# Per-group expert picks inside the attention stage, rows scattered to a region per expert, and expert tiles loaded by SyncE

## The diff under test

- The route stage is gone. In each attention step the batch that left attention 1 to 5 steps ago gets its second layer norm, transpose and logits; its transpose goes out of the same PSUM bank and copy as the attention sums. Steps go on to B + 10 (before B + 5).
- Every 8 (later 4) batches form a group. VectorE picks the two largest logits of a group in 16 small instructions spread over three steps; TensorE counts with two bf16 matmuls; each pick gets a slot in a region of its expert in DRAM (a region can hold all tokens).
- GpSimd scatters the normalized rows of each batch twice, once per choice, with two extra numbers behind each row (where its result goes, and its first slot). Eleven steps behind a group they are due; the last group is scattered after the steps. Padding rows of each region are filled by SyncE.
- Behind the steps VectorE makes tables of 72 entries: the expert of a tile and where it starts.
- ScalarE makes the high weights in four parts in the last steps, VectorE the low ones (before, ScalarE in one and GpSimd in two instructions in route). Down weights and biases are loaded by SyncE near the end of the attention (before, by GpSimd, the biases in route).
- In the expert stage SyncE loads a tile with a plain DMA from a register address; GpSimd only scatters results. VectorE forms the result index of a tile in one small instruction. The stage is unrolled over all tiles (before, 15 rounds of a loop of 4).
- Combine computes the two weights of a token (exponentials and all) first, and reads both rows of a token in one packet.

```diff
+PICKS = (range(0, 8), range(8, 16), range(16, 20), range(20, 24), range(24, 28), range(28, 32))
...
-                STEPS = range(B + 5)
+                STEPS = range(B + 10)
+                SCATTER = {}
+                for batches in PICKS[:-1]:
+                    each = 1 if batches[-1] < 20 else 2
+                    for i, b in enumerate(batches):
+                        SCATTER.setdefault(batches[-1] + 11 + i // each, []).append(b)
...
+                        sp.wait_ge(table, 1)
+                        for e in range(EXPERTS):
+                            at = sp.value_load(pad_at[0:1, e:e + 1], min_val=0, max_val=EXPERTS * REGION - P)
+                            sp.dma_start(sorted_rows[layer][bass.ds(at, P), :], pad_rows[P * e:P * e + P, :]).then_inc(pads_in, 16)
+                        sp.wait_ge(pads_in, 16 * EXPERTS)
...
+                        def deviation_after(k):
+                            pool.wait_ge(moments2, k + 1)
+                            nc.gpsimd.tensor_scalar(moments[:, k, 1:2], moments[:, k, 1:2], 1.0, EPS, ALU.mult, ALU.add).then_inc(eps2, 1)
+                            pool.wait_ge(eps2, k + 1)
+                            nc.gpsimd.tensor_tensor(moments[:, k, 1:2], moments[:, k, 1:2], minus_half[:, 0:1], ALU.pow).then_inc(rstd2, 1)
+                        def scatter(b):
+                            g = [b in batches for batches in PICKS].index(True)
+                            if b == PICKS[g][0]:
+                                pool.wait_ge(picking, PICK_OPS * g + PICK_OPS)
+                            for choice in range(2):
+                                pool.indirect_dma_start(sorted_rows[layer], bass.IndirectOffsetOnAxis(IDX[:, choice, b:b + 1], 0),
+                                                        XN2[:, b, :], None).then_inc(scattered, 16)
...
+                            for b in SCATTER.get(n, ()):
+                                scatter(b)
+
+                        for b in PICKS[-1]:
+                            scatter(b)
+                        pool.wait_ge(scattered, 16 * 2 * B)
...
+                        def transpose_tokens_after(k):
+                            pe.wait_ge(xn2_ready, k + 1)
+                            nc.tensor.transpose(bank_o[:, 2 * P:3 * P], XN2[:, k, 0:D], ident[:]).then_inc(xt2_done, 1)
+                        def logits(k):
+                            pe.wait_ge(os_ready, k + 4)
...
+                            nc.tensor.matmul(bank_x[:, 3 * P:3 * P + EXPERTS], OS[:, (k + 7) % 2, 2, :], gate[:],
+                                             start=True, stop=True).then_inc(out_done, 1)
...
+                            if is_batch(n - 7):
+                                transpose_tokens_after(n - 7)
...
+                            if is_batch(n - 7):
+                                logits(n - 7)
+                            if group_at(n, 9) is not None:
+                                rank(group_at(n, 9))
...
+                        def statistics_after(k):
+                            dve.wait_ge(x_done, k + 1)
+                            V.bn_stats(stats[:, k, :], X[:, k, :]).then_inc(stats2, 1)
+                        def moments_after(k):
+                            dve.wait_ge(stats2, k + 1)
+                            V.bn_aggr(moments[:, k, :], stats[:, k, :]).then_inc(moments2, 1)
+                        def normalize_after(k):
+                            dve.wait_ge(rstd2, k + 1)
...
+                            V.tensor_scalar(XN2[:, k, 0:D], X[:, k, :], moments[:, k, 0:1], moments[:, k, 1:2],
+                                            ALU.subtract, ALU.mult).then_inc(xn2_ready, 1)
...
-        def route(layer, gate, gate_b, w_high, w_low, dw, bias, gate_in, gu_in, params_read, low_ready):
...
-                    for n in range(-2, 8):
-                        step(n, n % 4)
-                    with engine.Fori(0, (S - 12) // 4) as j:
-                        for r in range(4):
-                            step(4 * j + 8 + r, r)
-                    for n in range(S - 4, S + 2):
-                        step(n, n % 4)
+                    for n in range(-2, S + 2):
+                        step(n, n % 4)
...
+                    @block.sync
+                    def _(sp):
+                        for n in range(S):
+                            at = sp.value_load(start_of[0:1, n:n + 1], min_val=0, max_val=EXPERTS * REGION + EXPERTS * P - P)
+                            need(sp, t_done, n - 3)
+                            need(sp, index_ready, n - 3)
+                            sp.dma_start(XG[:, n % 4, :], sorted_rows[layer][bass.ds(at, P), :]).then_inc(xg_in[n % 4], 16)
...
-                        def gather(n):
-
-                            need(pool, t_done, n - 3)
-                            pool.indirect_dma_start(XG[:, n % 4, :], None, xn_rows,
-                                                    bass.IndirectOffsetOnAxis(index[:, 0, n:n + 1], 0)).then_inc(xg_in[n % 4], 16)
...
+                                row = XG[:, (r + 2) % 4, :]
+                                nc.vector.tensor_scalar(index[:, n + 2:n + 3], row[:, D + 1:D + 2], my_slot[:, n + 2:n + 3], row[:, D:D + 1],
+                                                        ALU.not_equal, ALU.add).then_inc(index_ready, 1)
```

More of the change, by code:

```diff
@@ L144, in attention, with routing_constants, tokens @@
-        def attention(layer, gate, gate_b, w_low, dw, gate_in, gu_in, params_read):
+        def routing_constants(pool):
+            tables = ((1, SUBTILES, 0, 0), (P, B, 0, 0), (2 * P, B, 0, 2), (REGION, EXPERTS, 0, 0),
+                      (2 * P, 2 * EXPERTS, TRASH, 2), (1, 1, 0, 1))
+            parts, at = [], 0
+            for stride, size, base, by_partition in tables:
+                parts.append(counts_i[:, at:at + size])
+                nc.gpsimd.iota(parts[-1], [[stride, size]], base=base, channel_multiplier=by_partition).then_inc(drawn, 1)
+                at += size
+            nc.gpsimd.memset(not_earlier[:], -1.0).then_inc(drawn, 1)
+            nc.gpsimd.memset(ones_16[:], 1.0)
+            nc.gpsimd.memset(keep[:], 1.0).then_inc(drawn, 1)
+            nc.gpsimd.memset(keep_4[:], 1.0).then_inc(drawn, 1)
+            nc.gpsimd.memset(XN2[:, B - 2 * EXPERTS:B, :], 0.0).then_inc(drawn, 1)
+            pool.wait_ge(drawn, len(tables) + 4)
+            nc.gpsimd.affine_select(out=not_earlier[:], in_=not_earlier[:], compare_op=ALU.is_ge, fill=0.0,
+                                    base=0, pattern=[[-1, P]], channel_multiplier=1)
+            nc.gpsimd.memset(keep[:, :, 0:1], 0.0)
+            nc.gpsimd.memset(keep_4[:, :, 0:1], 0.0)
+            nc.gpsimd.tensor_copy(count[:], parts[0])
+            nc.gpsimd.tensor_copy(edge[:], parts[1])
+            nc.gpsimd.tensor_copy(first_slot[:], parts[3])
+            nc.gpsimd.tensor_copy(count_p[:], parts[5])
+            pad = XN2[:, B - 2 * EXPERTS:B, :]
+            nc.gpsimd.memset(pad[:, :, D + 1:D + 2], -1.0)
+            nc.gpsimd.tensor_copy(pad[:, :, D:D + 1], parts[4].unsqueeze(2)).then_inc(spread, 1)
+            def tokens():
+                pool.wait_ge(pads_out, 48)
+                nc.gpsimd.tensor_copy(XN2[:, :, D:D + 1], parts[2].unsqueeze(2)).then_inc(spread, 1)
+            return tokens
@@ L146, in attention @@
+        def attention(layer, gate, gate_b, w_low, w_high, bias, dw, split, gate_in, gu_in, params_read, low_ready):
             tag = f"L{layer}"
@@ L213, in attention, with group_at @@
                 wk_ready, wq_ready, wo_in = sem("wk_ready"), sem("wq_ready"), sem("wo_in")
+                moments2, eps2, rstd2, xn2_ready, xt2_done = sem("moments2"), sem("eps2"), sem("rstd2"), sem("xn2_ready"), sem("xt2_done")
+                stats2, picking, ranked, carry_set = sem("stats2"), sem("picking"), sem("ranked"), sem("carry_set")
+                scattered, table, high_ready = scatters[layer], sem("table"), sem("high_ready")
+                tables_ready, pads_in = sem("tables_ready"), sem("pads_in")
                 NORM = (slice(0, CHUNK), slice(CHUNK, 2 * CHUNK), slice(2 * CHUNK, 5 * CHUNK), slice(5 * CHUNK, B))
-                STEPS = range(B + 5)
+                STEPS = range(B + 10)
+                PICK_OPS = 16
+                def group_at(n, lag):
+                    for g, batches in enumerate(PICKS):
+                        if n == batches[-1] + lag:
+                            return g
+                    return None
+                SCATTER = {}
[3 more added lines that the diff above has]
+                        SCATTER.setdefault(batches[-1] + 11 + i // each, []).append(b)
                 def is_batch(n):
@@ L732, in _ @@
                                                 RD[:, n % 2, :].unsqueeze(2).to_broadcast([P, HEADS, HD]), ALU.mult).then_inc(on_ready, 1)
+                            else:
+                                if one:
+                                    one.without_first()
+                                if two:
```

(43 more changed lines are left out.)

641 lines of the change are left out of this document (312 added, 329 removed).

## The program it belongs to

```python
x = x + _xattn(_layernorm(x), ctx, ctx, Wq, bq, Wk, bk, Wv, bv, Wo, bo)
...
xf = _layernorm(x).reshape(4096, 128)
scores = softmax(xf @ gate_w.T + gate_b)
top_w, top_idx = top_k(scores, 2)
top_w = top_w / top_w.sum(-1, keepdims=True)
for e in range(8):
    h = silu((xf @ gw[e].T + gb[e]) * (xf @ uw[e].T + ub[e]))   # layer 0
    # layer 1: h = silu(xf @ w1[e].T) * (xf @ w3[e].T)
    y += comb[:, e] * (h @ dw[e].T + db[e])
x = x + y
```

## Baseline

| | us |
|---|---|
| median of 3 runs | 1058.86 |
| range of the runs | 1058.17 to 1399.01 |
| the profiled execution | 1059.06 |
| its span in the profile | 1057.2 |
| TensorE busy | 775.0 (73%) |
| VectorE busy | 611.6 (58%) |
| GpSimd busy | 520.3 (49%) |
| ScalarE busy | 475.8 (45%) |

### One profiled run, no edit

One profiled execution on the slowest core, in us unless ns is written; L12 is line 12 of the kernel. 1 busy time (PEld: TensorE's weight loads), 2 busy tenths in 40 slices (PEclk: granted clock), 3 DMA queues, 4 the chain that ended last, 5 costly groups with the idle time before them and its releaser, 6 DMA issues. The chain is left out here.

```text
span 1057.2 us, 20892 instructions
## 1 busy us (share of the span) xinstructions
PE 775.0 (73%) x5870; PEld 567.9 (54%) x5871; DVE 611.6 (58%) x1363; ACT 475.8 (45%) x1210; POOL 520.3 (49%) x512
## 2 busy tenths in 40 slices
PE   4899999944149999999425999999470387777770
PEld 2455555543139898899312555555270375666650
DVE  6566666565966666666387566667449722222225
ACT  2265666612115555555332555666230144444443
POOL 5344333132567667667233253431134767777760
PEclk8599999955559999999755898999755689999995
DMA  6555756360001111111343455564020011111117
GB/s 198 164 150 175 222 175 180 91 207 0 0 18 47 45 47 47 47 45 47 94 143 122 132 174 144 170 182 140 3 80 0 11 46 50 52 50 52 51 49 238
DMA packets 88081, 102.73 MB, mean 97 GB/s; under 512 B 11125, under 2 KB 62645, under 8 KB 87889
## 3 DMA queue, kind: packets, MB, share of 16 engines
q1 hardware_dynamic: 75840, 71.49, 23.0%
q0 software_dynamic: 11600, 30.43, 9.3%
q10 hardware_dynamic: 576, 0.00, 0.0%
HBM read 60.43 MB, written 40.89 MB: 96 GB/s over the span
## 5 line engine op out<-in xcount | busy, mean ns | idle before, releaser
L683 DVE TENSOR_REDUCE MX_L<-bank 128x4 f32<-128x512 f32 x256 | 164.3, 683 | 78.7 <-PE bank L428 75.4
L593 ACT ACTIVATE E_L<-bank 128x512 f32<-128x512 f32 x256 | 138.9, 595 | 88.6 <-PE bank L442 88.0
L1097 POOL DMA_INDIRECT results<-Y_F,index x144 | 142.0, 986 | 73.2 <-ACT Y_F L1180 46.9
L1092 POOL DMA_INDIRECT XG_F<-xn_rows,index x144 | 141.8, 985 | 44.0 <-issue 30.5
L1147 PE MATMUL bank<-dw_L,HT_F 102*128 (+2 forms) x864 | 128.2, 284 | 19.4 <-issue 15.7
L1147 PEld LDWEIGHTS bank<-dw_L,HT_F 102*128 102x128 f32 (+2 forms) x864 | 108.1, 191 | 38.4 <-issue 35.6
L1132 PE MATMUL bank<-w_high_L,XH_F 128*128 x288 | 106.4, 370 | 22.5 <-issue 18.0
L1204 DVE TENSOR_TENSOR XL_F<-bank,XH_F 128x128 fp32r<-128x128 f32 x144 | 41.2, 286 | 137.7 <-ACT XH_F L1169 137.7
L364 POOL TENSOR_TENSOR XB_L<-X,bo_L 128x128 f32<-128x128 f32 x64 | 29.3, 458 | 163.3 <-DVE X L740 163.1
L1169 ACT ACTIVATE XH_F<-bank 128x128 fp32r<-128x128 f32 x144 | 39.9, 277 | 140.2 <-PE bank L1138 139.5
L442 PE MATMUL bank<-QD_L,KC_L 97*128 97x512 f32 x256 | 98.2, 466 | 0.6 <-issue 0.4
(11 more groups left out here) (187 smaller groups left out, 1469.5 us busy)
## 6 DMA issues: line engine op xcount, KB each, us to landing
KC_L<-k_rows_L SPq DMA_DIRECT2D x16, 768.0 KB, 5.7
QD_L<-q_rows_L SPq DMA_DIRECT2D x128, 96.0 KB
k_rows_L<-KH_L SPq DMA_DIRECT2D x32, 256.0 KB, 4.1
q_rows_L<-QH_L SPq DMA_DIRECT2D x32, 256.0 KB, 3.1
R_C<-results SPq DMA_DIRECT2D x16, 512.0 KB, 6.0
k_rows_L<-KL_L SPq DMA_DIRECT2D x16, 256.0 KB, 5.1
q_rows_L<-QL_L SPq DMA_DIRECT2D x16, 256.0 KB, 3.4
xn_rows<-XN_R SPq DMA_DIRECT2D x16, 256.0 KB, 2.5
```

The costliest lines, as they stand in the source:

```text
L593: nc.scalar.activation(E[:, g, :, :], by_head(bank_st[g % 2][:]), ACT.Exp, scale=scale).then_inc(exp_done, 1)
L683: V.tensor_reduce(MX[:, n % 2, QUADS * g:QUADS * g + QUADS], by_head(bank_s[g % 2][:]), AX_X, ALU.max, negate=True).then_inc(max_done, 1)
L1092: pool.indirect_dma_start(XG[:, n % 4, :], None, xn_rows, bass.IndirectOffsetOnAxis(index[:, 0, n:n + 1], 0)).then_inc(xg_in[n % 4], 16)
L1097: pool.indirect_dma_start(results, bass.IndirectOffsetOnAxis(index[:, 1, n:n + 1], 0), Y[:, n % 4, :], None).then_inc(y_out[n % 4], 16)
```

## A guess before measuring

TensorE was taken to bound attention and layer 0's experts, GpSimd's indirect DMAs layer 1's experts. From 1059 us, 72 (route net of attention), 5 and 36 (experts) come off: 946, predicted 945 us, between 892 and 1005.

## Timing with the edit

Slower: a run takes 3.3% more time than it did.

The changed kernel is slower: 1095.03 us median (1084.43 to 1116.98) beside 1058.51 us of the kernel before, a ratio of 1.0334 with a 95% interval of 1.0293 to 1.0376. Its profiled execution took 1097.34 us with a span of 1095.6 us; the span before was 1057.2 us. The forecast was 945 us. One run of each kernel (1116.98 us, and 1399.01 us of the kernel before) lies over 1.5% above that kernel's fastest and is left out of the ratio.

A forecast was written before the change was run, and what follows sets the result against it.

The forecast's parts named there:

- Attention gives back 0.6 us per step, 20 us per layer.: Attention: transpose and logits add 0.4 us to TensorE, layer norm and picks 1.2 us to VectorE per step; cost 20 us per layer.
- The step before: Attention before the change: each step was taken as 6.5 us, with VectorE busy about 4.5 us of it.
- VectorE comes near its limit.: Attention: layer norm and picks add about 1.2 us per step to VectorE's 4.5 of 6.5 us, bringing it near its limit.
- Route's 88 us shrink to 32, 56 us removed per layer.: Last attention output to first expert matmul: nearly all of route is hidden, a scatter tail leaves about 32 us.
- Experts of layer 1 win 36 us, TensorE paces at 2.0 us a tile.: Layer 1 experts: without the gather, GpSimd's 2.5 us a tile becomes TensorE's 2.0 us; 0.5 us times 72 tiles.
- Experts of layer 0 win 5 us at most.: Layer 0 experts: bound by TensorE, 117.8 of 120 us busy, so the loop's end gives 5 us at most.
- Combine stays even.: Combine: no change in time, since its new weights chain runs under the first load.
- The strongest way to slower: Attention: scatters and extra VectorE work pace it, 2.5 us more per step, 160 us, about 1066 to 1080 us; slower 0.03.

## Afterwards

### Why the prediction was wrong

The main cause of the slower time is TensorE's clock in the two attention stages. The new layer norm of a finished batch is a chain of VectorE, GpSimd and VectorE again, and a TensorE transpose in the middle of each attention step waits for its end. TensorE stood there 22 times in layer 0's attention, 31 us in all and up to 3.1 us at a time. Among such stands its clock went to and fro between 2.4 and 1.2 GHz. At 1.2 GHz steps 17 and 18 of layer 0 took 9.7 us each; they had taken 5.7 and 4.9 us before the change. From first to last output the attentions went from 156 to 239 us and from 156 to 251 us. Adding some 430 useless matmuls a layer in those stands, with no cause of a stand taken away, kept the clock up (0.91 and 0.93 instead of 0.75 and 0.68), brought the two steps to 6.8 and 5.7 us and made the program 73 us faster, 1021.8 us. TensorE's own matmuls then kept it busy for 165 and 159 us (193 and 187 us less 28 us of useless ones) instead of 202 and 219 us: 38 and 60 us of the 83 and 94 us lost are the same work at the lower clock. These are busy times with modelled ends, so an estimate. Net, the two attentions won 27 and 43 us.

The clock is not all of it. Of layer 0's 83 us, 15 us arose in the last five steps, which went from 14.8 to 29.9 us (12 us in layer 1). There GpSimd was busy, or issuing, practically all the time with 18 row scatters of 1.28 us and the roots behind them, and TensorE waited. With all scatters moved behind the attention these five steps took 17.8 us. In the 26 steps ahead of them TensorE's idle time grew by 20 us and its busy time by 48 us.

What holds the chain up ahead of the last five steps is first GpSimd's 3.6 us split_heads, once in four batches. It does so in two ways: GpSimd takes the root only behind it, and VectorE's TENSOR_SCALAR over SBUF is held while it runs (2.40 us instead of 0.34, ending with it). With the order alone mended, on both engines, the runs took 1055.6 to 1095.4 us (median 1081.9), and the hold stood where the late root had been. With split_heads cut in four instructions besides, they took 986.4 to 1003.9 us, one outlier apart (median 1002.4). The Trainium skill, SBUF — State Buffer, section "Who interferes with whom", says that a VectorE copy or tensor_scalar in its two-port mode and a GpSimd instruction exclude each other over shared ports for a whole instruction, and that an instruction with one SBUF input outside that mode is free of it. The traces agree: 2.40 us for the one, and a bn_stats at 282 to 289 ns in all 50 cases where it was put into the kernel before, at a place where a TENSOR_SCALAR took up to 1.67 us.

Point by point:

- "Attention gives back 0.6 us per step, 20 us per layer." This is the step that failed. It priced the new work as engine time at an unchanged clock. As that the price was right: in the kernel with the order mended and split_heads cut, the steps at full clock were 0.50 and 0.61 us longer than the same steps before. The layers lost 83 and 94 us. Left out were three terms. One is the waits that the in-order TensorE would meet, some 20 us of idle time in layer 0 ahead of the last five steps. The second is the clock that fell among them: in the same steps TensorE was busy 48 us longer, of which the new work accounts for about 9 (26 steps at 0.35 us) and the lower clock for some 39, an estimate that fits the 38 us won back by the useless matmuls. The third is the 15 us of the last five steps behind GpSimd's scatters. The page shows the clock in a line of its own.
- The step before was put at 6.5 us; it was 5.0 us (155.7 us in 31 steps). This widened the room that VectorE and GpSimd seemed to have.
- "VectorE comes near its limit." It was busy 137 of 239 us, and 4.4 and 4.5 us of the 14th and 27th steps (5.7 and 5.5 us at full clock). Not a limit.
- "Route's 88 us shrink to 32, 56 us removed per layer." The mechanism held, the size was off in layer 0: 96 to 64 us there, 91 to 39 us in layer 1. (The 88 us were counted from 221.8 us, the last output lies at 214.0 us.) Of layer 0's shortfall, 21.6 us are the down weights: with that load cut in 96 and 7 partitions alone the gap was 42.4 us and the program 1080.6 us. The forecast had not priced the move of this load from four DMAs of GpSimd in steps 22 to 28 of the attention, which landed in 5.4 to 6.5 us, to one of SyncE in step 35, which took some 70 us. Why 39 and 42 us remain and not 32 was not taken apart.
- "Experts of layer 1 win 36 us, TensorE paces at 2.0 us a tile." Right in kind, and more: 51 us, from 182.6 to 131.2 us. TensorE paces, at 1.75 us a tile (100 us for 57 tiles), so the 1.9 us of busy time a tile that was read before was an upper bound of its need.
- "Experts of layer 0 win 5 us at most." 15 us, from 204.2 to 189.0 us. TensorE was busy 117.8 of 120 us before and is busy 120 of 120 us now, with 893 matmuls in that time instead of 812. A busy share near one, with modelled ends, did not say that TensorE was at its peak.
- "Combine stays even." Nearly: the ends are 3 and 7 us longer, not taken apart.
- The strongest way to slower was named as scatters and VectorE work pacing the attention by 2.5 us a step, to 1066 to 1080 us. The size was close (2.7 and 3.0 us a step), by luck, since the main cause was another: with all scatters behind the attention it still took 222 and 245 us. Scatters did pace the last five steps. The 1095 us lie above the 1066 to 1080 us because the attentions lost 178 us instead of 160 and the ends another 12 us; what was to be won came to 151 us of the 153 forecast.

What stays open: the attention with the order mended and split_heads in four still takes 201 and 203 us at a clock of 0.85 and 0.82, against 156 us before. Of the stands left there in layer 0, 10.5 us in all, 7.5 us lie in the last five steps, behind the scatters; what lowers the clock in the steps ahead of them, the 10th and 11th for one, was not found (the 10th ran at 0.78 in the kernel before too). A kernel with all of it mended, the load of the down weights too, was not run.

### What to carry to other kernels

Before work is woven into a stage that TensorE bounds, list what TensorE itself will wait for in each step, and and keep slack between the last link of a chain over other engines and the matmul that needs it (a whole step of slack was not tried here). The engine time of the work was right and only about a fifth of the loss. Look at the steps in which a pipeline drains by themselves: they took 1.9 to 3.4 us each before, and 18 scatters of 1.28 us fell into five of them. Read the clock line of the page as a term of the sum: a stage at full clock has a loss of up to a factor of two in store, which stands of 1 to 3 us set free here, and a step in which TensorE is busy for 9.7 of 9.7 us at 1.2 GHz looks like a full engine. When a reordering takes a wait away and the time doesn't follow, look for an instruction that has become longer than its minimum and ends together with another engine's.

### What the hardware showed unexpectedly

- TensorE at 1.2 GHz stayed there for whole steps in which it was busy without a break: in layer 1 steps 25 to 32 went by at a granted clock of 0.50, although those from 28 on contain none of the chunk work; steps 28 to 30 took 7.9 to 8.0 us there, and 4.7 to 5.1 us in layer 0, where they were entered at full clock. Busy is what the profile shows, with modelled ends. The Trainium skill, TensorE: Matmul & The Clock Gate, Part 1, says that the default is the throttled state and that activity releases it; the run with useless matmuls agrees (0.68 to 0.93 in layer 1), while these eight steps, busy throughout and still at 0.50, do not fit it as far as the profile's busy time goes.
- One DMA of 103 partitions, issued by SyncE, went through its 103 packets of 16,384 bytes in turn, 0.61 us each, 69 us in all, and kept the whole core idle for 30 us. Cut in DMAs of 96 and 7 partitions the same packets were through in 10 us, and before the change four DMAs of these 103 partitions, issued by GpSimd, landed in 5.4 to 6.5 us each. The Trainium skill, DMA: Bandwidth & Descriptors, section "Why a DMA increments its semaphore by 16 and not by 1", says that a copy is spread over the largest number of engines up to 16 that divides its outer dimension on both sides; 103 is prime, and the trace of SyncE's load agrees.
- Beside GpSimd's instruction of 3.6 us VectorE's TENSOR_SCALAR took up to 2.79 us. The kernel before had paid for such a hold in plain sight, in its route stage: a VectorE COPY of 128x256 took 7.03 us beside a GpSimd TENSOR_TENSOR of 7.25 us.

```profile
254.62 7.25 POOL L835 TENSOR_TENSOR w_low_L<-w_low_L,w_high_L 128x3264 fp32r<-128x3264 f32 x1 [20.18 <-ACT w_high_L L890]
...
254.99 7.03 DVE L956 COPY PR_R<-T_R 128x256 f32<-128x256 f32 x1
```
